# Issuing the load of image 1 from ScalarE's DMA queue instead of SyncE's

## The chip, the cores and the metric

The kernel runs on all 8 NeuronCores of one Trainium2 chip. Each core runs the same program on two of the 16 images and talks to no other core. The time of a run is the device time of the slowest core, in microseconds (us). A profiled execution has a span for each core, from its first to its last instruction; the page of the profile is that of the slowest core.

## What is computed

The input is 16 images of 256 channels and 16 by 16 pixels. Each core first normalises every pixel over its channels, runs a deformable attention over 8 by 8 patches with 4 sampled keys each (queries, a small depthwise convolution, an offset per key, sampled keys and values, a position bias from a three-layer network, a softmax) and adds the result to the image. It then runs a soft mixture of slots over the pixels of each image (dispatch softmax, a 256 to 1024 to 256 network with GELU on 1024 slots, combine softmax) and adds that too. The core of the reference, cut:

```python
x = x + _L0_conv_ref(_ln_c(x), ...)        # deformable attention
t = _to_tokens(x)
t = t + _L0_ffn_ref(_ln_t(t), ...)         # soft slots and the 256-1024-256 network
x = _from_tokens(t, x)

def _ln_c(v, eps=1e-06):
    m = jnp.mean(v, axis=1, keepdims=True)
    s = jnp.var(v, axis=1, keepdims=True)
    return (v - m) / jnp.sqrt(s + eps)
```

## The kernel before

A core holds its two images in one tile `xs`, 128 partitions by 4 blocks by 256 channels: blocks 0 and 1 are image 0, blocks 2 and 3 are image 1. All small weights come from one tensor `small` in memory, 4085 columns of 4 bytes in each of 128 rows, and are loaded in four column ranges into one tile (`small_operands` in the profile, `cols` in the code). The first range (`FOR_QUERIES`, 425 columns, 212.5 KB) holds the identity matrix that every transpose of TensorE needs, the weights of the queries and of the convolution. The second range (539.5 KB) serves the position bias, the third (521.5 KB) the sampling, the fourth (385 KB) the rest.

Every engine has its own hand-written order, and engines meet by semaphores only. The instructions that matter here:

- SyncE (SP) issues every load in one queue: image 0 (L291), image 1 (L292), the first range of `small` (L293, semaphore `early`), the second (L294), two columns of 128 words (L297), the third (L298), the slot embeddings (L299), the fourth (L300) and `w1` (L301). Later it loads `w2` and stores the four blocks of the output.
- VectorE (DVE) takes the statistics of image 0 as soon as `x_loaded` is full (L466), the variance (L472, L474), then the statistics of image 1 after `x1_loaded`. GpSimd (POOL) raises the variance to the power of minus a half (L316), and DVE writes the normalised pixels `xn_tok` (L480), image 0 before the variance of image 1.
- TensorE (PE) first runs 16 matmuls on zeros (`keep_clock(16)`, L1288), waits for `early`, and then transposes the normalised pixels of each image as they come (`normed_channels`, L1294, 4 transposes per image). The next ones are the queries (L1303), the tokens (L1313) and the offsets (L1321), again with matmuls on zeros between them.
- ScalarE (ACT) loads its GELU table with a first activation on a column of ones (`load_table`, L925), and then waits for the transposes of image 0 and writes `xn_ch` with the gains of the channels, which lie in the first range of `small` too (`normed`, L932). Its Tanh of the offsets by group is L961 (`th_g`).

Everything after that (position bias, attention, slots, the large network) is in the same hand-written orders. PE's order is a list of some 100 steps at the end of its block.

Of the kernel before, what the change touches and what calls it, by code (L numbers as in the profile page):

```python
# [31 lines left out]
TILES = TOK // P  # L32
TT = IMAGES * TILES
# [101 lines left out]
def program(nc, x, small, w1, w2, slot_embeds, out):  # L135

    TERMS = ((0, 0), (1, 0), (0, 1))
    with ExitStack() as scope:
        def sem(name):
            return scope.enter_context(nc.semaphore(name))  # L140

        def sb(name, shape, dt=F32, within=scope):
            return within.enter_context(nc.sbuf_tensor(name, shape, dt))
# [7 lines left out]
        def col(name):  # L151
            first, end = COLS[name]
            return cols[:, first:end]
# [4 lines left out]
        xs = sb("xs", [P, TT, DIM])  # L158
# [97 lines left out]
        g = type("Signals", (), {n: sem(n) for n in names.split()})  # L256
# [30 lines left out]
        with nc.Block() as block:  # L287

            @block.sync
            def _(sp):  # L290
                sp.dma_start(xs[:, 0:TILES], x[0].rearrange("t p d -> p t d")).then_inc(g.x_loaded, 16)  # L291
                sp.dma_start(xs[:, TILES:TT], x[1].rearrange("t p d -> p t d")).then_inc(g.x1_loaded, 16)  # L292
                sp.dma_start(cols[:, 0:FOR_QUERIES], small[:, 0:FOR_QUERIES]).then_inc(g.early, 16)  # L293
                sp.dma_start(cols[:, FOR_QUERIES:FOR_BIAS], small[:, FOR_QUERIES:FOR_BIAS]).then_inc(g.for_bias, 16)  # L294
                for column, name in ((b2_col, "cpb_b2"), (w3_col, "cpb_w3")):
                    lo, hi = COLS[name]
                    sp.dma_start(column[:], small[0:1, lo:hi].rearrange("o p -> p o")).then_inc(g.columns_got, 16)  # L297
                sp.dma_start(cols[:, FOR_BIAS:FOR_SAMPLES], small[:, FOR_BIAS:FOR_SAMPLES]).then_inc(g.for_samples, 16)  # L298
                sp.dma_start(se_n, slot_embeds.rearrange("(e p) d -> p e d", p=P)).then_inc(g.se_got, 16)  # L299
                sp.dma_start(cols[:, FOR_SAMPLES:LOADED], small[:, FOR_SAMPLES:LOADED]).then_inc(g.late, 16)  # L300
                sp.dma_start(w1_in, w1.rearrange("(h p) f -> p h f", p=P)).then_inc(g.w1_got, 16)  # L301

                sp.wait_ge(g.w1_split, HALVES * FF_BANKS)
                sp.dma_start(w2_in, w2.rearrange("(f p) d -> p f d", p=P)).then_inc(g.w2_got, 16)
                for n in range(TT):
                    sp.wait_ge(g.y_ready, n + 1)
                    sp.dma_start(out[n // TILES, n % TILES], xs[:, n]).then_inc(g.stored, 16)
                sp.wait_ge(g.stored, 16 * TT)
# [609 lines left out]
            def _(act):  # L918
# [3 lines left out]
                def load_table(function, i):  # L922

                    act.wait_ge(g.warm_ready, 1)
                    act.activation(warm[:, i + 1:i + 2], warm[:, 0:1], function)  # L925

                def normed(m):
                    act.wait_ge(g.xnT_ready, m + 1)
                    act.wait_ge(g.early, 16)
                    for h in range(HALVES):  # L930
                        part = slice(h * TOK, (h + 1) * TOK)
                        act.activation(xn_ch[:, m, part], ps_normed[m][:, part], ACT.Identity,  # L932
                                       bias=col("ln_b_ch")[:, h:h + 1], scale=col("ln_g_ch")[:, h:h + 1])\
                            .then_inc(g.xn_ch_ready, 1)
# [181 lines left out]
                def slot_embeds_high(n):  # L1116
# [3 lines left out]
                    copy(se_p[0][:, d, half * BANK:(half + 1) * BANK], ring_bank("seT", 0, n)[:],  # L1120
                         scale=col("gamma_slot")[:, d:d + 1]).then_inc(g.se_hi_done, 1)

                load_table(ACT.Gelu, 0)
                normed(0)
                normed(1)
# [679 lines left out]
```

## Time and profile before

| | |
|---|---|
| median of 3 runs | 196.23 us (196.13 to 196.97) |
| span of the profiled execution, slowest core (core 7) | 194.8 us |
| spans of the 8 cores | 192.8 to 194.8 us |
| PE busy | 186.6 us, 96% of the span |
| PE weight loads | 152.2 us, 78% |
| DVE, ACT, POOL busy | 95.3, 94.7, 72.0 us |
| chain that ended last | PE 89%, DMA 4%, DVE 3%, ACT 2%, issue 1% |

The busy share of PE counts the matmuls on zeros at the start as well, so it doesn't tell that PE does useful work there. The chain that ended last is the better view: it is followed back from the last instruction, and what stands in it is what the end waited for. Times in the rows are microseconds from the start of the span of the core that is named; landings are counted from the start of the issuing instruction.

### The profile page before, as it was taken

The numbers are of one execution on the slowest core, as the hardware profiler recorded it, in microseconds if no ns is written. First come the engines' busy times: TensorE is split into PE (matmuls) and PEld (weight loads), VectorE is DVE, ScalarE is ACT, GpSimd is POOL, SyncE is SP. The second block draws the span as 40 slices with busy tenths as digits, with TensorE's granted clock in tenths as the row PEclk, the third lists the DMA queues.
The fourth block names the chain that finished last, engine by engine and source line by source line (L and its number), as shares of the span: only waits on it lengthen the run. The fifth ranks groups of instructions, "written<-read, shape, count | busy, mean of one in ns | idle before, by whom it ended". The sixth has DMA issues, their size and how long they took to land.

```text
span 194.8 us, 3009 instructions; the slowest of 8 cores (192.8 to 194.8 us)
## 1 busy us (share of the span) xinstructions
PE 186.6 (96%) x1110; PEld 152.2 (78%) x1110; DVE 95.3 (49%) x204; ACT 94.7 (49%) x188; POOL 72.0 (37%) x72
## 2 busy tenths in 40 slices
PE   6798999989999999999999999999999999999994
PEld 5556464545568778998988889898889988998994
DVE  2557654587818964395275257243620522321360
ACT  3079995747426896365123548746410431312230
POOL 2212759961700007355172203240420762362500
PEclk9999999999999999999999999999999999999999
DMA  6898000000070000000000000000000000000001
GB/s 121 171 292 284 20 3 3 0 0 3 1 198 17 0 3 0 0 2 3 0 0 3 3 0 0 0 3 0 0 27 3 27 0 0 3 0 0 0 3 54
DMA packets 4350, 6.08 MB, mean 31 GB/s; under 512 B 496, under 2 KB 3696, under 8 KB 4336
## 3 DMA queue, kind: packets, MB, share of 16 engines
q1 hardware_dynamic: 4336, 5.89, 11.2%
q8 instruction: 9, 0.15, 0.3%
q14 instruction: 5, 0.04, 0.1%
HBM read 5.37 MB, written 0.52 MB: 30 GB/s over the span
## 4 chain that ended last, share of the span: by engine, by line
PE 89%; DMA 4%; DVE 3%; ACT 2%; issue 1%; SPq 0%; DVEq 0%
PE bank L1277 64%; PE bank L1398 7%; DMA small_operands<-small 4%; PE bank L1409 2%; PE bank L1486 2%; PE bank L1496 2%; PE bank L1505 2%; PE bank L1387 1%; PE bank L1288 1%; PE bank L1443 1%; PE bank L1558 1%; PE bank L1340 1%; PE bank L1303 1%; PE bank L1418 1%; ACT L978 1%
## 5 line engine op out<-in xcount | busy, mean ns | idle before, releaser
L340 POOL TENSOR_TENSOR hidden_lo<-h_f,hidden_hi 128x512 fp32r<-128x512 f32 x32 | 43.5, 1359 | 84.1 <-DVE hidden_hi L753 84.1
L1090 ACT ACTIVATE h_f<-bank,col_rec 128x512 f32<-128x512 f32 x32 | 21.8, 688 | 32.7 <-PE bank L1277 25.6
L1277 PE MATMUL bank<-comb_hi,hidden_hi 128*128 128x256 f32 x128 | 36.6, 286 | 0.0
L1277 PE MATMUL bank<-comb_lo,hidden_hi 128*128 128x256 f32 x128 | 36.2, 283 | 0.0
L1277 PE MATMUL bank<-comb_hi,hidden_lo 128*128 128x256 f32 x128 | 36.2, 283 | 0.0
L753 DVE CAST hidden_hi<-h_f 128x512 fp32r<-128x512 f32 x32 | 17.2, 537 | 35.2 <-ACT h_f L1090 19.4
L1277 PE MATMUL bank<-z_hi,disp_hi 128*128 128x512 f32 x64 | 26.1, 407 | 0.5 <-issue 0.5
L1277 PE MATMUL bank<-z_lo,disp_hi 128*128 128x512 f32 x64 | 25.2, 393 | 0.0
L1277 PE MATMUL bank<-z_hi,disp_lo 128*128 128x512 f32 x64 | 25.2, 393 | 0.0
L1277 PEld LDWEIGHTS bank<-comb_hi,hidden_lo 128*128 128x128 f32 x128 | 24.5, 191 | 0.3
L1277 PEld LDWEIGHTS bank<-comb_hi,hidden_hi 128*128 128x128 f32 x128 | 24.5, 191 | 0.3
L1277 PEld LDWEIGHTS bank<-comb_lo,hidden_hi 128*128 128x128 f32 x128 | 24.5, 192 | 0.0
L1398 PE MATMUL bank<-h,small_operands 128*128 128x512 f32 x32 | 16.8, 607 | 0.3 <-ACT h L992 0.3
L1277 PEld LDWEIGHTS bank<-z_hi,disp_hi 128*128 128x128 f32 x64 | 12.1, 188 | 3.0 <-issue 0.9
L1277 PEld LDWEIGHTS bank<-z_lo,disp_hi 128*128 128x128 f32 x64 | 12.0, 188 | 2.8
L1277 PEld LDWEIGHTS bank<-z_hi,disp_lo 128*128 128x128 f32 x64 | 12.1, 189 | 2.1
L1288 PE MATMUL bank<-blank 128*128 128x512 f32 x34 | 11.8, 496 | 1.5 <-POOL blank L397 1.5
L601 DVE TENSOR_SCALAR h<-bank,b_col 128x512 f32<-128x512 f32 x14 | 10.4, 749 | 5.0 <-PE bank L1398 4.1
L920 ACT ACTIVATE comb_hi<-bank 128x512 fp32r<-128x512 f32 x8 | 4.7, 595 | 15.7 <-PE bank L1505 15.7
L992 ACT ACTIVATE h<-bank,small_operands 128x512 f32<-128x512 f32 x16 | 10.6, 685 | 1.7 <-PE bank L1387 1.2
L1387 PE MATMUL bank<-disp_hi,cpb_w 128*128 128x512 f32 x14 | 11.1, 796 | 0.0
L1288 PEld LDWEIGHTS bank<-blank 128*128 128x128 f32 x34 | 7.8, 243 | 3.8 <-POOL blank L397 1.5
(167 smaller groups left out, 347.0 us busy)
## 6 DMA issues: line engine op xcount, KB each, us to landing
w_in<-w SPq DMA_DIRECT2D x2, 1024.0 KB, 10.9
logits<-slot_embeds SPq DMA_DIRECT2D x1, 1024.0 KB, 12.5
small_operands<-small SPq DMA_DIRECT2D x1, 539.5 KB, 8.1
small_operands<-small SPq DMA_DIRECT2D x1, 521.5 KB, 9.1
xs<-x SPq DMA_DIRECT2D x2, 256.0 KB, 3.3
out<-xs SPq DMA_DIRECT2D x4, 128.0 KB, 1.7
small_operands<-small SPq DMA_DIRECT2D x1, 385.0 KB, 13.3
small_operands<-small SPq DMA_DIRECT2D x1, 212.5 KB, 7.3
```

The costliest lines, as they stand in the source:

```text
L340: pool.tensor_tensor(lo, h_f[:, i % 2], hi.bitcast(F32), ALU.subtract).then_inc(g.h_lo_ready, 1)
L601: dve.tensor_scalar(h2[:, n % H2_BUFS], ps_h2[n % 2], b2_col[:], 0.0, ALU.add, ALU.max).then_inc(g.h2_dve_ready, 1)
L753: dve.tensor_copy(h_p[s % 2][0][:, fh * BANK:(fh + 1) * BANK], h_f[:, i % 2]).then_inc(g.h_hi_ready, 1)
L920: return act.activation(dst, src, ACT.Copy, **kw)
L992: act.activation(h1[:, n % 2], ps_pre[n % 2], ACT.Relu, bias=col("cpb_b1")).then_inc(g.h1_ready, 1)
L1090: act.activation(h_f[:, i % 2], ring_bank("up", p, i)[:], ACT.Gelu, scale=col_rec[:, p, i // 2:i // 2 + 1])\
L1277: last = pe.matmul(ps, stationary[u], moving[v], start=first and i == 0 and j == 0, stop=final and i == len(steps) - 1 and j == len(TERMS) ...
L1288: pe.matmul((ring[RING_BANKS - 1] if bank is None else bank)[:], blank[:, 0:P], blank[:], start=True, stop=True)
L1387: pe.matmul(ps_pre[n % 2], w, pos_all[:, i], start=True, stop=True).then_inc(g.pre1_ready, 1)
L1398: pe.matmul(ps, col("cpb_w2"), h1[:, n % 2], start=True, stop=True).then_inc(g.h2_ps_ready, 1)
L1409: last = pe.matmul(ps[pair * BLOCK:(pair + 1) * BLOCK], w3_pair[:], h2[:, (PAIRS * t + pair) % H2_BUFS], start=True, stop=True)
L1486: last = pe.transpose(ps[:, e * TOK + t * P:e * TOK + (t + 1) * P], logits[:, t, tile(2 * k + e)], ident)
```

## The change

The load of image 1 leaves SyncE's queue, where it stood second, and becomes the first instruction of ScalarE, ahead of its table load. Bytes, shapes, semaphore (`x1_loaded`) and the instruction that waits for it stay the same. Everything behind it on SyncE moves up by one place.

```diff
@@ SyncE's block
                 sp.dma_start(xs[:, 0:TILES], x[0].rearrange("t p d -> p t d")).then_inc(g.x_loaded, 16)
-                sp.dma_start(xs[:, TILES:TT], x[1].rearrange("t p d -> p t d")).then_inc(g.x1_loaded, 16)
                 sp.dma_start(cols[:, 0:FOR_QUERIES], small[:, 0:FOR_QUERIES]).then_inc(g.early, 16)
@@ ScalarE's block
+                act.dma_start(xs[:, TILES:TT], x[1].rearrange("t p d -> p t d")).then_inc(g.x1_loaded, 16)
                 load_table(ACT.Gelu, 0)
                 normed(0)
```

## Rows read from the trace of the kernel before

**Rows 1.** Spans and granted clock of all cores.
```profile
core 3: 192.8 us, clock 1.000
core 4: 193.8 us, clock 1.000
...
core 7: 194.8 us, clock 0.999
```

**Rows 2.** Start of core 7's last-ending chain: start us, us, what.
```profile
1.72 7.30 DMA small_operands<-small
...
9.06 0.67 PE bank L1294 x4
...
15.38 0.20 ACT th_g L961
```

**Rows 3.** Start of the same chain on core 3.
```profile
0.73 3.02 DMA xs<-x
3.75 0.02 issue
...
13.38 0.20 ACT th_g L961
```

**Rows 4.** Start of the same chain on core 4.
```profile
1.22 4.57 DMA xs<-x
5.79 0.02 issue
...
14.32 0.20 ACT th_g L961
```

**Rows 5.** Core 7's timeline, first 10 us: start, us, engine line op, [idle before].
```profile
0.72 1.28 ACT L925 ACT_TABLE_LOAD   x1 [0.72 <-PEq L1790]
0.73 0.43 SPq L291 DMA_DIRECT2D xs<-x  x1
...
1.21 0.46 SPq L292 DMA_DIRECT2D xs<-x  x1
...
2.02 0.20 ACT L925 ACTIVATE warm<-warm 128x1 f32<-128x1 f32 x1
...
3.84 0.75 DVE L466 BATCH_NORM_STATS2 stats<-xs 128x6 f32<-128x256 f32 x2 [3.84 <-DMA xs<-x]
...
4.94 1.59 SPq L300 DMA_DIRECT2D small_operands<-small  x1
...
6.57 2.69 SPq L301 DMA_DIRECT2D w_in<-w  x1
...
9.76 1.94 ACT L932 ACTIVATE xn_ch<-bank,small_operands 128x256 f32<-128x256 f32 x4 [7.54 <-PE bank L1294]
```

**Rows 6.** Issues of line 292 alone, core 7: image 1's time to landing.
```profile
L292 SPq DMA_DIRECT2D xs<-x x1: 457/457/457, 1.2 to 1.2; - x1
...
DMA to landing us min/median/max: 3.6/3.6/3.6
```

**Rows 7.** Core 7 by microsecond: PE, PEld, DVE, ACT, POOL, clock, DMA share, GB/s.
```profile
2.00:3.00 1.00, 1.00 (x4) 0.72 (x3) 0.00 (x0) 0.21 (x2) 0.00 (x0) 1.00 0.81 240
3.00:4.00 1.00, 1.00 (x4) 0.81 (x3) 0.16 (x1) 0.00 (x0) 0.00 (x0) 1.00 1.20 256
4.00:5.00 1.00, 1.00 (x4) 0.80 (x3) 0.96 (x6) 0.00 (x0) 0.00 (x0) 1.00 1.05 90
5.00:6.00 1.00, 1.00 (x4) 0.74 (x3) 0.83 (x4) 0.00 (x0) 0.70 (x1) 1.00 0.65 90
6.00:7.00 1.00, 1.00 (x5) 0.80 (x4) 0.89 (x5) 0.00 (x0) 0.00 (x0) 1.00 0.64 105
```

**Rows 8.** DMA issues, 212.5 KB range: KB and us to landing, cores 3 and 7.
```profile
small_operands<-small SPq DMA_DIRECT2D x1, 212.5 KB, 4.9
...
small_operands<-small SPq DMA_DIRECT2D x1, 212.5 KB, 7.3
```

## The prediction

> **What bounds the kernel now.** I start with the spans of the cores [rows 1]. They differ by 2.0 us, although all run the same program at a full clock, so something at the start or the end varies between cores. The chains that ended last say what. On core 7, the slowest, the chain comes from the landing of the first range of `small`: issued at 1.72, landed 7.30 us later at 9.02, and then the transposes L1294, which need the identity matrix in it [rows 2]. On core 3 it comes from image 0, landed at 3.75, over the statistics and the normalisation [rows 3]. On core 4 it comes from image 1, issued at 1.22 and landed at 5.79 [rows 4]. All of these chains meet in ACT's Tanh `th_g`, which starts at 15.38, 13.38 and 14.32. From there to the end of the span core 7 takes 194.8 - 15.38 = 179.4 us, core 3 takes 192.8 - 13.38 = 179.4 us, core 4 takes 193.8 - 14.32 = 179.5 us [rows 1 to 4]. So the time is the start of `th_g` on the slowest core plus a constant, and nothing that the loads do later changes it.
>
> That gives a small model with three terms. `th_g` starts at the latest of
> - the landing of image 0 plus 13.38 - 3.75 = 9.63 us [rows 3],
> - the landing of image 1 plus 14.32 - 5.79 = 8.53 us [rows 4],
> - the landing of the first range plus 15.38 - 9.02 = 6.36 us [rows 2].
>
> On core 7 image 0 is read from 3.84 on [rows 5], which would allow 13.5; image 1 landed at 1.21 + 3.6 = 4.8 [rows 6], which would allow 13.3; the range gives 15.4. Image 0 may therefore land 1.9 us later and image 1 2.05 us later (at 6.85) on that core without any cost, and an earlier range is worth its full amount up to 1.9 us. The question is what the change does to the landing of L293 on the slowest core.
>
> **The change part by part.** *ACT's new first instruction.* An issue of this kind takes SP 0.43 to 0.46 us [rows 5]. ACT's table load and first activation now run from 0.72 to 2.22; behind the issue they end about 0.5 us later, at 2.7. ACT then idles 7.54 us before L932 at 9.76 [rows 5]. Cost: nothing, covered by some 7 us; without that cover it would be 0.46 us.
>
> *SP's queue.* The image 1 issue goes, and every instruction behind it starts 1.72 - 1.21 = 0.51 us earlier [rows 2, 5]: the range L293 first. The later ones gain nothing, since no chain goes through them; L300 and L301 took 1.59 and 2.69 us to issue [rows 5], so SP is held back there by something other than its own work, and may give the half microsecond back at that place. Nobody waits for it.
>
> *Image 1.* Issued at about 0.72 instead of 1.21 if ACT gets through at once. It may land up to 0.49 earlier, which is hidden.
>
> *Image 0.* It loses its head start. Before, it had the DMA engines for itself for about half a microsecond; now both images move together. The trace doesn't show two queues at once, so I bound it: at best it lands as now at 3.8, at worst with the last bytes of both images, which is where image 1 lands now, 4.8 [rows 6]. I take 4.4. On core 7 all of this is under the 1.9 us of slack. On cores like core 3, where image 0 is the chain, it costs up to 1 us, but core 3 has 194.8 - 192.8 = 2.0 us to spare [rows 1]. Cost to the time: nothing; if it were to land past 5.7 on core 7 it would count in full.
>
> *The first range, the only term that counts.* Upper bound of the gain: its landing moves with its issue, 0.51 us. Lower bound: its landing is set by what goes through the DMA engines. In the microsecond from 2 to 3 they moved 240 GB/s at a share of 0.81, from 3 to 4 it was 256 GB/s at a share of 1.20, which is more than full [rows 7]; that is the 512 KB of the two images, and an issue that is half a microsecond earlier finds the engines just as occupied. What could still be won is the first microsecond at the rate of the second: (256 - 240) / 256 = 0.06 us. Behind that comes a stretch in which the engines are occupied 0.64 to 1.05 and move only 90 to 105 GB/s [rows 7]; it is there that the range waits, until 9.02. I read this as slow answers to the reads of the range, not as lack of descriptors, since later descriptors were queued all the time. This stretch starts when the images are through. On core 3 the same load took 4.9 us, on core 7 7.3 [rows 8], which shows that its length varies by more than anything the change moves. So the gain lies between 0.06 and 0.51 us, and below zero too, since the stretch can grow when the two queues mix in another way. I take 0.2, nearer to the lower end, because of the share of 1.20. The range will find image 0 out of its queue a little before image 1 is through, which is what lifts it above 0.06.
>
> The Trainium skill speaks against a larger gain ("DMA: Bandwidth & Descriptors", section "Issuing engines are not separate DMA queues"): DMAs from several engines run on the same 16 DMA engines, and issuing from more than one saves only the issuing time. By that rule the gain would be at most one issue, 0.46 us by the trace's duration; the share of 1.20 agrees.
>
> *Sum.* Core 7's `th_g` goes from 15.38 to 15.18, its span from 194.8 to 194.6. The median of the runs lies 196.23 - 194.8 = 1.4 us above the span of the profiled execution, and I keep that distance: 196.23 - 0.2 = 196.0 us. About 0.5% (1.0 us) is what a measurement of this kernel can tell from no change, so this forecast is a "same".
>
> **The rivals.**
> *The two queues take turns at issuing (no effect).* SP and ACT come free at the same moment, 0.72 and 0.73 [rows 5]. If descriptors are made for one of them at a time, the order stays image 0 (0.73 to 1.16), image 1 (to 1.6), range (from about 1.65), which is the schedule of now with 1.72. Then the change doesn't do what it says, and the time stays at 196.2. For it: SP's issues now run back to back, 0.73 + 0.43 = 1.16 to 1.21, with 0.05 between them [rows 5]. Against it: nothing in this trace, as one queue alone issues. If ACT went first, image 0 would start 0.46 later, which is in the slack. The skill's page "Perfetto Trace Analysis", section "DMA Instruction — HWDGE (DVE, Sync)", says that the descriptor generator is locked for exclusive use, and that the wait for the lock is inside the recorded duration of the instruction. No row here shows two issuers; by that rule one of the first two issues would be recorded at about 0.9 us in place of 0.44, and 196.2 would be the time.
>
> *The range overtakes image 1 (faster).* In its own queue the range has 256 KB ahead of it and no longer 512 KB. If the queue of ACT starts later or gets smaller turns than SP's, the slow stretch starts earlier by up to 256 KB at 250 GB/s [rows 7] = 1.05 us. The range then lands at about 8.0, above what image 0 allows on core 7 (13.5 against 14.35 for `th_g`), and the time is 196.23 - 1.05 = 195.2. The hard limit is image 0's path, -1.9 us, 194.3. For it: the table load stood first on ACT at 0.72 and takes 1.28 us [rows 5]; if it still goes ahead of the DMA, image 1 is issued only at 2.0, and has 2.05 us of slack. Against it: the DMA is written ahead of it, and both engines start at the same time.
>
> *Image 1 gets stuck behind the range (slower).* If packets of image 1 share DMA engines with the slow reads of the range, image 1 takes part in the stretch of 90 GB/s from 4 us on. It decides from a landing at 6.85 on core 7. Core 4 shows that this can happen in part even in one queue: image 1 took 4.57 us there, while 3.6 us on core 7 [rows 4, 6]. At the worst it lands 7.3 us after a 1.2 issue, at 8.5, which gives `th_g` at 17.0 and 1.65 us more: 197.9. It needs image 1 to be still moving at 4 us, as its tail was before (share 1.05 from 4 to 5, [rows 7]), and to lose 2 us there.
>
> **How the numbers follow.** Forecast (0.06 to 0.51 gained, or a little lost as the slow stretch varies) 0.50, time 196.0, its own range 195.6 to 196.4. Turns at issuing 0.18, 196.2. Overtaking 0.20, 195.2. Stuck 0.12, 197.9, of which a part only reaches 197.2. The first two are within 0.5% (195.25 to 197.2). Overtaking lies at the edge, so I give it 0.17 for faster and 0.03 for same; stuck gives 0.10 for slower and 0.02 for same; 0.01 of the forecast goes to either side for the variation of the landing, as cores differ by 2.4 us in it [rows 8]. Together: faster 0.18, same 0.71, slower 0.11. For 8 in 10 the range goes down past the overtaking case's 195.2 to 195.0, and up to 197.1.
>
> **What would show it right or wrong.** In the profile of the changed kernel: ACT's issue at 0.72 with 0.43 to 0.46 us and L292 (the range now) issued at 1.21 say that the queues work side by side; a duration near 0.9 on either says that they take turns. The chain of the slowest core should still begin with `small_operands<-small`, its landing at about 8.8; `th_g` minus that landing should be 6.36 and the rest 179.4. Image 0 should land at about 4.4 and image 1 before 4.8. If the chain of the slowest core begins with image 1 after 6.85, the slow rival holds; if the landing of the range is at 8.0 or before with image 1 later than 4.8, it is the fast one. The forecast is wrong altogether if the 179.4 us after `th_g` change, or if the distance between span and measured time does, as a second queue might make the work around the span longer; no row bounds that.

## The result, and the profile after

The changed kernel takes 198.45 us in the median of 5 runs (197.57 to 198.66), the kernel before beside it 196.59 us. The ratio is 1.0098, with a 95% interval of 1.0079 to 1.0118: slower by 1.9 us, where 196.0 and a range up to 197.1 were predicted. Two later measurements of the same kernel gave 1.0050 (1.0017 to 1.0083) and 1.0049 (1.0027 to 1.0071). They agree in sign, and their medians of 196.92 and 196.87 us lie inside the predicted range, so part of the first miss is the share of executions in which a core lost clock; this is told below. Executions in which the chip slowed a whole die, or that took over 1.5% more than the fastest of the same kernel, are left out of the comparisons.

The spans of the cores, to be held against [rows 1]:

```profile
core 0: 193.2 us, clock 1.000
core 1: 194.9 us, clock 1.000
core 2: 193.7 us, clock 1.000
core 3: 196.7 us, clock 0.991
core 4: 194.8 us, clock 1.000
core 5: 193.1 us, clock 1.000
core 6: 196.6 us, clock 0.991
core 7: 193.8 us, clock 1.000
```

Two things are new. In each pair (0 and 1, 2 and 3, 4 and 5, 6 and 7) one core is late and the other is not, and the two slowest cores have a mean clock below 1. Core 3, now the slowest, has this start of its chain (columns as in [rows 2]):

```profile
0.73 5.44 DMA xs<-x
6.17 0.02 issue
6.19 0.75 DVE stats L465 x2
...
10.56 0.77 PE bank L1294 x4
11.32 0.93 PE bank L1303 x4
12.26 1.58 PE bank L1288 x3
...
17.30 0.20 ACT th_g L960
```

Before, the chain of this core began with image 0 too, landed at 3.75 with `th_g` at 13.38 [rows 3]. Now image 0 lands at 6.17 and `th_g` starts at 17.30. From there to the end it is 196.7 - 17.30 = 179.4 us as before, so the whole loss lies ahead of `th_g`. Its size against core 7 of before [rows 2] is 17.30 - 15.38 = 1.92 us.

How the issues went, in the timeline of the same core (columns as in [rows 5]):

```profile
0.72 0.47 ACTq L1122 DMA_DIRECT2D xs<-x  x1
...
0.73 0.44 SPq L291 DMA_DIRECT2D xs<-x  x1
1.22 0.46 SPq L292 DMA_DIRECT2D small_operands<-small  x1
1.23 1.28 ACT L924 ACT_TABLE_LOAD   x1 [1.23 <-PEq L1790]
...
9.30 0.66 PE L1294 MATMUL bank<-small_operands,xn_tok 128*128 128x128 f32 x4 [2.44 <-DMA small_operands<-small]
```

Both queues issue at once, 0.47 and 0.44 us long, and nobody takes turns. The range is issued at 1.22, half a microsecond earlier than in [rows 2], and lands at about 9.26, just ahead of the transposes at 9.30. On the slowest core of before it landed at 9.02. On this core the earlier issue brought nothing; over the eight cores the landings spread from 6.7 to 9.3, and from 6.6 to 9.0 before.

And the same core by microsecond (columns as in [rows 7]):

```profile
2.00:3.00 1.00, 1.00 (x4) 0.72 (x3) 0.00 (x0) 0.71 (x2) 0.00 (x0) 1.00 0.52 148
3.00:4.00 1.00, 1.00 (x4) 0.81 (x3) 0.00 (x0) 0.00 (x0) 0.00 (x0) 1.00 1.25 246
4.00:5.00 1.00, 1.00 (x4) 0.77 (x4) 0.00 (x0) 0.00 (x0) 0.00 (x0) 1.00 0.78 135
...
7.00:8.00 1.00, 0.00 (x0) 0.00 (x0) 0.96 (x5) 0.00 (x0) 0.56 (x1) 1.00 0.90 260
8.00:9.00 1.00, 0.00 (x0) 0.00 (x0) 0.84 (x5) 0.00 (x0) 0.14 (x1) 1.00 1.09 273
...
10.00:12.00 2.00, 1.44 (x8) 0.60 (x8) 0.74 (x2) 1.65 (x4) 0.24 (x2) 0.85 0.95 255
12.00:14.00 2.00, 2.00 (x7) 1.07 (x7) 1.34 (x5) 1.23 (x3) 0.00 (x0) 0.50 1.01 343
14.00:16.00 2.00, 2.00 (x12) 1.11 (x11) 1.03 (x5) 0.88 (x2) 0.94 (x1) 0.79 1.03 249
```

In the microseconds from 2 to 4 core 7 of before moved 240 + 256 = 496 KB [rows 7], nearly the two images. Here it is 148 + 246 = 394 KB, and some of that may already be the range. So over 100 KB of the images are still to be moved at 4 us, when the slow stretch begins. The second thing is in the last three rows: TensorE stood idle from 6.86 to 9.30, and was then granted 0.85, 0.50 and 0.79 of its clock (0.50 is the level of 1.2 GHz). Three matmuls on zeros took 1.58 us.

The idle time ahead of the first transposes doesn't decide alone which core falls. In the same execution core 4 stood idle 2.00 us there and kept its clock. Core 6 stood idle only 0.60 us there, and 1.15 us ahead of the transposes of image 1, and fell (first core 4, then core 6, columns as in [rows 5] and [rows 7]):

```profile
9.01 0.66 PE L1294 MATMUL bank<-small_operands,xn_tok 128*128 128x128 f32 x4 [2.00 <-DMA small_operands<-small]
...
10.00:12.00 2.00, 2.00 (x11) 1.16 (x11) 0.75 (x5) 1.74 (x4) 0.19 (x1) 1.00 1.01 352
```

```profile
8.68 0.67 PE L1294 MATMUL bank<-small_operands,xn_tok 128*128 128x128 f32 x4 [0.60 <-DVE xn_tok L479]
...
10.00:12.00 2.00, 1.50 (x8) 0.84 (x8) 0.73 (x2) 0.83 (x2) 0.19 (x1) 0.65 0.94 293
```

What separates them in the profiles of the changed kernel is when the transposes of image 1 start: at 10.49 to 10.66 on the four cores that fell, by 10.28 on all that didn't. Of the other versions some cores kept the clock with later ones, up to 11.26, and one lost it at 10.37, so this is no rule.

### The profile page after: what moved, and what is told of

Same layout as the page of the kernel before. It is cut to its first block, busy times and chain, and to the rows that moved or that the text cites. A ratio compares the mean times of both kernels' runs of the same rounds, so it can differ in the third digit from the quotient of the medians.

```text
span 196.7 us, 3009 instructions; the slowest of 8 cores (193.1 to 196.7 us)
## 1 busy us (share of the span) xinstructions
PE 187.0 (95%) x1110; PEld 151.7 (77%) x1110; DVE 95.3 (48%) x204; ACT 94.8 (48%) x188; POOL 72.0 (37%) x72
## 4 chain that ended last, share of the span: by engine, by line
PE 89%; DVE 4%; DMA 3%; ACT 1%; issue 1%; POOL 1%; DVEq 0%
PE bank L1277 63%; PE bank L1398 7%; DMA xs<-x 3%; PE bank L1409 2%; PE bank L1486 2%; PE bank L1505 2%; PE bank L1496 2%; PE bank L1288 1%; PE bank L1387 1%; PE bank L1303 1%; PE bank L1443 1%; PE bank L1558 1%; PE bank L1340 1%; POOL rstd L315 1%; PE bank L1418 1%
```

## The experiments

The theories. The matmuls on zeros ahead of the first transposes are called fills here. **A**: the images side by side delay image 0, and the reads of the range behind them catch their tail; a late TensorE falls to the lower clock and pays again. **C**: the range is at fault, as it is issued half a microsecond earlier. Others stand with their runs.

**More fills in the changed kernel.**

```diff
-                keep_clock(16)
+                keep_clock(22)
```

> The changed kernel, with 22 instead of 16 matmuls on zeros ahead of the first transpose. Theory A (late image plus clock): of the 1.9 us that the slowest core lost, some 1.5 us is TensorE running at 1.2 GHz from 12 to 14.4 us, after it had stood idle from 6.9 to 9.3 us. With six more fills that idle time is gone: granted clock 1.00 on all cores, the path from image 0's landing to th_g back at 9.6 us, the slowest span near 195.2, median about 197.0. Rival B (the landing alone, the clock only a companion): the time stays at 198.4, whatever the clock. A cost that would show as well: where the range lands early, six fills of 0.37 us could hold up the first transposes, at most 1 us on the fast cores, which are not the slowest.

Ratio 1.0071 (1.0037 to 1.0106), median 197.84. In the profiled execution every core kept 1.00 up to 30 us; image 0 landed at 6.35 on core 1 and `th_g` came at 15.98, 9.63 later, the undisturbed length. But the fills held the first transposes to 8.2 to 9.2 us on all cores, and cores 2 and 3 lost clock far behind the start (180.3 and 180.5 us from `th_g` to the end). So the length of the path came out as expected, the total did not (197.0 was expected), and the run doesn't tell how much of the loss was the clock's.

**The same in the kernel before.**

```diff
-                keep_clock(16)
+                keep_clock(22)
```

> The kernel before, with 22 instead of 16 matmuls on zeros. Control for the run with 22 in the changed kernel. Theory A: before the change no core fell to the lower clock, so more fills win nothing, 196.2 to 196.6; on cores whose range lands early they may hold up the transposes. If it gets faster by 0.5 us or more, the gain of fills is not the changed kernel's own.

Ratio 1.0029 (0.9991 to 1.0067): nothing gained, as expected, but the median of 197.07 is above the expected 196.6. `th_g` came at 14.6 to 15.8. Cores 0 and 1 ended 181.2 and 181.3 us after `th_g`, with 0.99 of the clock in the rest of the kernel, which the change doesn't touch.

**Image 1 behind ScalarE's table load.**

```diff
-                act.dma_start(xs[:, TILES:TT], x[1]...).then_inc(g.x1_loaded, 16)
                 load_table(ACT.Gelu, 0)
+                act.dma_start(xs[:, TILES:TT], x[1]...).then_inc(g.x1_loaded, 16)
```

> The changed kernel, with the load of image 1 behind ScalarE's table load and first activation, so that it is issued at about 2.2 us and not at 0.72. Theory A (image 0 is late because image 1 moves beside it): image 0 lands at 3.8 again on all cores, image 1 at about 5.5 to 7, the range first at 8 to 9; slowest span 193.5 to 195, median 195.0 to 196.5. Rival C (image 0 is late because the slow reads of the range are issued half a microsecond earlier behind it): the range is issued at 1.22 here too, so image 0 lands at 5 or later on some cores and the median stays above 197.5.

Ratio 1.0019 (0.9989 to 1.0050). The issue didn't go where I had put it. In the timeline of core 6:

```profile
0.72 1.28 ACT L924 ACT_TABLE_LOAD   x1 [0.72 <-PEq L1790]
0.73 0.42 SPq L291 DMA_DIRECT2D xs<-x  x1
0.86 0.42 ACTq L1123 DMA_DIRECT2D xs<-x  x1
...
4.81 0.75 DVE L465 BATCH_NORM_STATS2 stats<-xs 128x6 f32<-128x256 f32 x2 [4.81 <-DMA xs<-x]
```

It went out at 0.86, while the table load was still running. Only 0.13 us of lead for image 0, and it was read at 3.5 to 4.8 on all cores in place of 4.0 to 6.2. The delay passed to image 1 (7.1 on core 1), which has slack. The range was issued at 1.2 as in the changed kernel: C by itself is out as the cause of image 0's delay. The expected median of 195.0 to 196.5 was missed, at 197.15: image 1 was late on core 1 (`th_g` at 15.40), and cores 1 to 3 took 179.9 to 180.6 us from `th_g` to the end, more than the 179.4 of before, with clock lost far behind the start. As the two images still moved side by side, this run doesn't test A in the form that was expected.

**Both images in one load, one queue.**

```diff
-                sp.dma_start(xs[:, 0:TILES], x[0]...).then_inc(g.x_loaded, 16)
-                sp.dma_start(xs[:, TILES:TT], x[1]...).then_inc(g.x1_loaded, 16)
+                sp.dma_start(xs[:], x.rearrange("m t p d -> p (m t) d")).then_inc(g.x_loaded, 16)
@@ VectorE's block
-                                dve.wait_ge((g.x_loaded, g.x1_loaded)[m], 16)
+                                dve.wait_ge(g.x_loaded, 16)
```

> The kernel before, with both images in one DMA on SyncE's queue (512 KB), image 0 is waited for by that one. The range is issued at 1.2 as in the changed kernel, but there is one queue. Theory D (two queues cost more than the bytes): both images land when the second landed before, 4.8, th_g by the images' path at 14.4, under the range's path; the median stays at 196.0 to 196.6. Rival E (image 0 pays just for the bytes of image 1 beside it): image 0 lands at 5.4 to 6.2 on some cores here as well, and the median is at 197.5 or more with a lower clock on some core.

Ratio 1.0127 (1.0040 to 1.0215), from three executions of 197.84 to 200.50. Theory D falls: with a single queue the images landed at 6.77 on core 3 and at 4.3 to 6.1 on the others, and core 3 was granted 0.73 of the clock from 10 to 12 us and 0.50 from 12 to 16. So a late landing needs no second queue; 512 KB asked for at 0.73 are enough. (Image 0 can't be read here before both images are through, so its own delay doesn't show apart.) The microsecond from 2 to 3 of each core's span shows the start, on cores 4 and 5 (columns as in [rows 7]), first before, then in the changed kernel, then with one load:

```profile
2.00:3.00 1.00, 1.00 (x4) 0.71 (x4) 0.00 (x0) 0.21 (x2) 0.00 (x0) 1.00 0.85 245
...
2.00:3.00 1.00, 1.00 (x4) 0.71 (x3) 0.00 (x0) 0.21 (x2) 0.00 (x0) 1.00 0.83 247
```

```profile
2.00:3.00 1.00, 1.00 (x4) 0.71 (x3) 0.00 (x0) 0.71 (x2) 0.00 (x0) 1.00 0.50 135
...
2.00:3.00 1.00, 1.00 (x4) 0.71 (x3) 0.00 (x0) 0.71 (x2) 0.00 (x0) 1.00 0.82 272
```

```profile
2.00:3.00 1.00, 1.00 (x4) 0.71 (x3) 0.00 (x0) 0.21 (x2) 0.00 (x0) 1.00 0.49 122
...
2.00:3.00 1.00, 1.00 (x4) 0.71 (x3) 0.00 (x0) 0.21 (x2) 0.00 (x0) 1.00 0.80 269
```

Before, the two move the same. With 512 KB asked for at once, one of them gets half. It was so in all four pairs with one load (98 to 134 against 246 to 270 GB/s), and in the three profiles of the changed kernel core 4 was the half one once and the full one twice. It is not bound to a core.

**The range and all the rest held until both images have landed.**

```diff
+                sp.wait_ge(g.x_loaded, 16)
+                sp.wait_ge(g.x1_loaded, 16)
                 sp.dma_start(cols[:, 0:FOR_QUERIES], small[:, 0:FOR_QUERIES]).then_inc(g.early, 16)
```

> The changed kernel, where SyncE waits until both images have landed before it issues the range and all the rest. One look, for the landings alone. Theory A (the two images slow each other): image 0 still lands at 5 to 6.2 us on one core of each pair (0 and 1, 2 and 3, 4 and 5, 6 and 7), image 1 at 6 to 7. Theory F (the tail of the images is caught by the slow reads of the range behind them, the core's own or its neighbour's, and would be through by 4 us without them): both images land by 4.8 on all cores. Under both the range lands later, 8 to 12, and the kernel is slower than the changed one by 1 to 4 us.

The landings speak for F, although image 1 on core 7 landed at 5.2 and not by 4.8. The DMA issues of core 7, the worst of the eight:

```profile
xs<-x ACTq DMA_DIRECT2D x1, 256.0 KB, 4.5
xs<-x SPq DMA_DIRECT2D x1, 256.0 KB, 4.0
small_operands<-small SPq DMA_DIRECT2D x1, 212.5 KB, 4.5
```

Image 0 lands 3.2 to 4.0 us after its issue on all cores (5.4 on core 3 of the changed kernel), image 1 3.4 to 4.5 (6.3). The pairs still start unequally, 153 and 237 GB/s from 2 to 3 us on cores 0 and 1, but without reads of the range there is nothing to be caught in. So the delay has two parts: side by side, image 0 is read at 3.9 to 4.8 in place of 3.5 to 4.1; the reads behind the images make 6.2 of that. Which of them isn't told here, as the wait holds back everything that SyncE loads later. The time of this kernel, 198.3 in its one execution and so no slower than the changed one, comes from the range, which lands at 7.6 to 9.8 (2.7 to 4.6 us after its own issue), and from a mean clock of 0.991 on core 7.

**The range ahead of image 1, in two ways.** With one queue:

```diff
-                sp.dma_start(xs[:, TILES:TT], x[1]...).then_inc(g.x1_loaded, 16)
                 sp.dma_start(cols[:, 0:FOR_QUERIES], small[:, 0:FOR_QUERIES]).then_inc(g.early, 16)
+                sp.dma_start(xs[:, TILES:TT], x[1]...).then_inc(g.x1_loaded, 16)
```

> The kernel before with one queue, order image 0, range, image 1. Theory F (what stands behind the range waits for its slow reads): image 0 at 3.5 to 3.9, range at 6 to 7.5, image 1 at 7 to 8.5 on the worst core, which by image 1's path (8.53 us to th_g) is 15.5 to 17: median 196.5 to 198.5. If image 1 lands before 6.85 everywhere, order alone is worth up to 1 us: median 195.3.

Ratio 1.0159 (1.0133 to 1.0186). Image 0 was read at 3.5 to 4.0, the range landed 4.3 to 5.7 us after its issue at 1.2, and image 1 at 7.2 to 8.3. Order alone doesn't help; what stands behind the range pays. In the microsecond from 3 to 4 core 1 moved 105 GB/s, where it was 287 before: the slow stretch begins with the range. The median of 199.13 is above the expected 198.5; four cores also fell to the lower clock, which the expectation didn't count. With ScalarE's queue:

```diff
+                act.wait_ge(g.blank_done, 1)
                 act.dma_start(xs[:, TILES:TT], x[1]...).then_inc(g.x1_loaded, 16)
```

> The changed kernel, where ScalarE waits for the memset of the zeros (done at about 1.45 us) before it issues image 1, so image 0 and the range (1.21) are both ahead. A delay of only 0.13 us had image 0 back at 3.5 to 4.8. Theory A: image 0 now lands at 3.5 to 4.0 on all cores, as with one queue; the range at 6 to 7.5, about 1 us earlier than in the kernel before on its worst core; image 1 at 5.5 to 7.5, its slack ends at 6.85. Median 195.3 to 196.8, no core at the lower clock by an idle TensorE. Rival G (image 1 gets caught behind the range's slow reads): image 1 lands past 7.5 on some core, median 197 or more.

Ratio 1.0281 (1.0218 to 1.0343), with 200.66 to 202.56 us, where theory A was given 195.3 to 196.8. Image 0 is read at 3.6 to 3.8, the range lands by 6.8, image 1 at 1.48 + 7.51 = 8.99 on core 0: rival G. Its own queue doesn't save image 1 from the reads of the range. Core 0 then, from 10 to 14 us:

```profile
10.00:12.00 2.00, 1.09 (x4) 0.71 (x4) 1.15 (x7) 0.65 (x2) 0.90 (x2) 0.52 1.00 338
12.00:14.00 2.00, 1.95 (x8) 0.97 (x8) 0.31 (x1) 1.18 (x3) 0.00 (x0) 0.50 1.02 298
```

**The range on ScalarE's queue.**

```diff
-                sp.dma_start(cols[:, 0:FOR_QUERIES], small[:, 0:FOR_QUERIES]).then_inc(g.early, 16)
+                act.dma_start(cols[:, 0:FOR_QUERIES], small[:, 0:FOR_QUERIES]).then_inc(g.early, 16)
                 load_table(ACT.Gelu, 0)
```

> The kernel before, with the range and not image 1 as ScalarE's first instruction; both images stay on SyncE. If an early start of the slow reads helps, the range lands at 5 to 6.5, no longer the bound, and images at 4.5 to 5.5: median 194.8 to 196. If the slow reads hold up whatever shares the DMA engines with them (as theory F has it), image 0 lands at 5 to 6 and the median is at 197 to 198.5, like the changed kernel.

Ratio 1.0224 (1.0203 to 1.0245), median 200.45. Image 0 landed 5.4 to 6.6 us after its issue on every core, not on one of each pair, and image 1 at up to 8.4. The range did gain: 5.2 to 6.4 us after an issue at 0.72 it had landed by 7.2, where it was 9.0. The images lost more: the median is above both ranges that were expected, and five cores fell to the lower clock. Reads of the range beside an image delay it.

**The two images swapped between the queues.**

```diff
-                sp.dma_start(xs[:, 0:TILES], x[0]...).then_inc(g.x_loaded, 16)
+                act.dma_start(xs[:, 0:TILES], x[0]...).then_inc(g.x_loaded, 16)
                 load_table(ACT.Gelu, 0)
```

> The kernel before with image 0 on ScalarE's queue (first instruction) and image 1 on SyncE's, ahead of the range. The same bytes side by side, but image 0 has nothing behind it in its own queue and goes out at the same moment. If the place in the queue decides (the queue of the range serves the range when its image is through), image 0 and 1 share the delay differently: image 1 lands at 5 to 6, image 0 at 6 to 7 as image 1 does in the changed kernel, median 198.5 to 200. If only the bytes side by side count, it is like the changed kernel: 197.5 to 198.7.

Ratio 1.0171 (1.0136 to 1.0206), median 199.84. The place decides: on core 1 the image on ScalarE's queue took 6.1 us and the one on SyncE's 4.4, where it was 6.5 and 4.5 in the changed kernel. The image that the range doesn't follow in its own queue lands later. Probably the range takes over the turns of the queue whose image is through; no row shows the turns.

**The second range held until image 1 has landed**, in the changed kernel and in the one before:

```diff
+                sp.wait_ge(g.x1_loaded, 16)
                 sp.dma_start(cols[:, FOR_QUERIES:FOR_BIAS], small[:, FOR_QUERIES:FOR_BIAS]).then_inc(g.for_bias, 16)
```

> The changed kernel with the same wait: image 1 on ScalarE's queue, the range at 1.21, the second range only when image 1 has landed. Tells which reads catch the tail of the images. If it is the second range: both images land by 4.8 as when everything was held, median 195 to 196. If it is the range itself, that starts at 1.21 here as in the changed kernel: image 0 still at 5 to 6.2 and image 1 at 6 to 7 on one core of each pair, median 197.5 to 199, with a lower clock on some core.

Ratio 1.0060 (1.0028 to 1.0092). The wait holds back all that stands behind the second range too. Image 0 was still read at 5.5 on cores 1, 2 and 4, so the range alone catches it. No core in this profile went past 5.5, where it was 6.2, which hints that the loads behind the range add to it. The ratio doesn't tell: the median was 197.07, under the expected 197.5 to 199, and the changed kernel beside it had 196.92.

> The kernel before (one queue), where SyncE waits for image 1's landing (about 4.8) before it issues the second range (539.5 KB) and what follows. With the range alone behind the images it landed 2.7 to 4.6 us after its issue in the run that held it back. Theory H (the range is slow since the second range moves beside it): the range lands at 5.5 to 7.0 in place of 6.6 to 9.0, th_g is set by the images' path at 13.3 to 13.8, slowest span 193.3, median 194.6 to 195.3. Against it (the first touch of these rows is slow by itself): range at 6.6 to 9.0 still, median 196.0 to 196.6. If the second range lands too late for the bias weights (it landed at 10.3, is first waited for on the chain at about 12.6), some of the gain is lost.

Ratio 0.9947 (0.9930 to 0.9965), median 195.36, where 194.6 to 195.3 was expected. The range landed 4.3 to 5.4 us after its issue, in place of 4.9 to 7.3 [rows 8], and all spans came to 192.8 to 193.3. (The figure of 2.7 to 4.6 us in the expectation is from the run that held everything; there the second range followed at once, and what was out of the way were the images.) Repeated:

> The kernel before with the second range held until image 1 has landed, once more, for its interval. Spans 192.8 to 193.3 on all cores in the first look, all set by the images' path. If that stands: ratio 0.992 to 0.997, median 195.2 to 195.6. If it was a good draw of the landings: 0.997 or more.

Ratio 0.9962 (0.9948 to 0.9976), median 195.32. Core 7, again the slowest, begins with image 1 and has nothing of the range on its chain:

```profile
1.20 4.36 DMA xs<-x
5.56 0.02 issue
...
13.90 0.20 ACT th_g L962
```

Theory H holds, for the second range together with what stands behind it. This version beats both kernels, by 0.9 us against the one before. All eight cores end within 0.5 us of each other, the slowest by the images' path.

**The changed kernel again, twice, with no edit.**

> The changed kernel once more, beside the others on one chip, for its landings core by core. Theory F and the clock: image 0 late (over 5 us) on one core of most pairs, the slowest core at the lower clock between 10 and 15 us if TensorE stood idle for over 2 us before its first transposes; median 197.5 to 198.7, ratio 1.008 to 1.012.

> The changed kernel, once more, as the partner of the run with 19 fills. Two measurements gave 1.0098 and 1.0050; they differ in how many executions had a core at the lower clock (4 of 5, 3 of 10). Expected: ratio 1.005 to 1.010, executions with a core below a mean clock of 0.993 at 198.3 or more, the others at 196.3 to 197.6.

Ratios 1.0050, where 1.008 to 1.012 was expected, and 1.0049, just under the expected 1.005. With the first measurement there are 26 executions. In 8 of them a core had a mean clock of 0.991, and they took 198.26 to 198.94 us. The other 18 took 196.25 to 197.57, median 196.85. Nothing lies between. In the first measurement 4 of 5 were of the upper kind, later 4 of 21; that is enough to explain why 1.0098 became 1.005. Why the shares differ stays open. Among 38 executions of the kernel before in the last two comparisons, none had a core below 0.998.

**Three more fills in the changed kernel.**

```diff
-                keep_clock(16)
+                keep_clock(19)
```

> The changed kernel with 19 instead of 16 matmuls on zeros, beside the changed kernel on the same chip. 22 of them kept the clock up at the start but held the first transposes until 9 us on every core. Three more end at about 8 us, before a late range or image. Theory A (image 0's delay and the lower clock each have a part): no stretch at 0.5 between 10 and 15 us, rest of the path as in the changed kernel; 1.0 to 1.5 us less than the changed kernel in those of its executions that fell to the lower clock, the same in the others; median 196.8 to 197.4, ratio 1.003 to 1.006. Theory B (the clock has no part): as the changed kernel.

Ratio 1.0064 (1.0032 to 1.0096): no gain. Two of 7 executions had a core at 0.990 and 0.991 all the same and took 198.28 and 198.59 us, so fills of this number don't prevent it, and the 1.0 to 1.5 us that theory A promised for such executions weren't won. But its profile gives a twin for core 3 of the changed kernel. Core 1 here:

```profile
0.73 5.56 DMA xs<-x
6.29 0.02 issue
...
10.68 0.76 PE bank L1294 x4
11.44 0.58 PE bank L1303 x4
12.02 0.90 PE bank L1288 x3
...
15.92 0.20 ACT th_g L960
```

Image 0 lands 0.12 us later than on core 3 there, the transposes of image 1 start 0.12 later, and the clock is 1.00 throughout. `th_g` comes at 15.92 and not at 17.30. Corrected by the 0.12 us, the lower clock cost 17.30 - 15.92 + 0.12 = 1.50 us. Core 6 of the changed kernel, which fell in the same execution, gives about the same without a twin: image 0 landed at 6.10 and `th_g` came at 17.16, which is 17.16 - 6.10 - 9.63 = 1.43 us late.

## Why the prediction was wrong, step by step

The image 0 term of the model of `th_g` held where the clock was 1.00: on core 2 of the changed kernel image 0 landed at 4.69 and `th_g` came at 14.32, 9.63 us later as forecast. The image 1 term was some 0.2 us too long: on core 1 image 1 landed at 7.21 and `th_g` came at 15.50, 8.29 us later and not 8.53. The 179.4 us behind it held on every core of the changed kernel. ScalarE's issue cost nothing, and SyncE's range went out at 1.22, as predicted. That they might take turns is refuted by 0.47 and 0.44 us side by side. The Trainium skill's page "Perfetto Trace Analysis", section "DMA Instruction — HWDGE (DVE, Sync)", has the descriptor generator locked for one user and the wait inside the recorded duration. These rows show no such wait.

**The step that failed is image 0.** I put it at 4.4, "at worst with the last bytes of both images", 4.8. That took the rate of before, 240 and 256 GB/s, as given. The rate of one core of each pair about halves when both images are asked for at 0.73. The images' tail then meets the reads of the range, and image 0 lands at 6.17, past the 5.7 at which it was to count. With nothing behind the images it landed by 4.75 on all cores, so the bound of 4.8 would have held but for those reads. By 9.63 us that gives 15.80, so 15.80 - 15.38 = 0.42 us of loss. The range, landed at 9.26, would have given 15.62 on this core, so image 0 was ahead of it by only 0.18 us; on core 6 it was clear (15.73 against 8.22 + 6.36 = 14.58). The 0.42 us agree in size with the executions that kept their clock: 196.85 against 196.2 to 196.6 of before.

**The term that was missing is the clock.** On core 3 `th_g` came 1.50 us later than 15.80. 0.42 + 1.50 = 1.92 us, the whole difference of the spans. The idle time of TensorE ahead of its first transposes stood in the trace of before (7.84 to 9.06 on core 7, clock still 1.00), and I didn't price what follows from it. The price when a core falls is measured. What makes one fall stays open: in the three profiles of the changed kernel the four that fell had image 0 at 5.64 to 6.27, but two others with 5.74 and 5.88 kept their clock.

**The range's gain** of 0.2 us can be neither confirmed nor denied. In the first profile the latest landing was 9.26, a loss of 0.24, inside the spread that I named but not in the sum; in the two repeats it was 8.36 and 8.55. The mean over the eight cores was 7.93 before, and 7.90, 7.19 and 7.49 in the three profiles of the changed kernel. It didn't matter for the time, since on the slowest core of each of the three an image came last.

**The rivals.** Stuck behind the range was the right mechanism, at 0.12 and 197.9 us, but I saw only image 1 in danger; it did land late (0.72 + 6.49 = 7.21 on core 1). Image 0 decided on the slowest core here and in one of the two repeats; in the other image 1 did (landed at 7.46 on core 5), as the rival has it. Overtaking, at 0.20, had it the wrong way round: the two runs that put the range ahead of image 1 cost 1.6% and 2.8%. My reading that the slow stretch starts when the images are through was wrong in cause. It starts with the range's own reads, as the run with the range ahead of image 1 shows, and the loads behind it make it longer, as the held version shows.

The Trainium skill's rule ("DMA: Bandwidth & Descriptors", section "Issuing engines are not separate DMA queues"), that a second issuing engine saves only issuing time, agrees as a limit to the gain. The cost of 0.5 to 1.0% is what the runs add to it.

## What to carry to other kernels

A load that is issued earlier can delay the one that is needed first; before moving it to a second queue, ask which transfer loses its head start, and what slow reads come right behind. Here holding back loads that nobody needs yet (the second range and those behind it) was worth 0.9 us, and issuing one earlier cost 0.6 to 1.9. Where TensorE waits for such a load, the delay can be paid twice, in the wait and in the clock after it.

## What the runs showed of the hardware that was not expected

- Of two neighbouring cores that each ask for 512 KB at 0.73 us of their spans, one starts at about half the rate: 122 and 269 GB/s from 2 to 3 us with one load, 135 and 272 with two queues, while 256 KB and then 256 KB half a microsecond later give 245 and 247. The sum falls from 492 to 391. Each core's time counts from its own start, so no row tells how the two microseconds lie to each other. The Trainium skill ("DMA: Bandwidth & Descriptors", section "Specifications") gives 716 GB/s for the memory that two cores share; the measured sums are well below, so that bound alone doesn't explain it. What they wait for stays open.
- The range, 212.5 KB in rows of 1.7 KB, took 4.9 to 7.3 us with the images ahead and the second range behind, 4.3 to 5.5 with the second range and all behind it held, 2.7 to 4.6 without the images. Its reads delayed what ran beside them in another queue of the same core as well as in the same one.
- A DMA that stands behind an activation on ScalarE's queue doesn't wait for it: it was issued at 0.86 us, while the table load ran from 0.72 to 2.00.
- TensorE, idle from 6.9 to 9.3 us and then at work again, was granted 1.2 GHz from 12 to 14 us. In the twin with three more fills it was idle only from 8.7 to 9.3 and kept 2.4 GHz. But a core that was idle from 7.0 to 9.0 kept it too, and one that was idle for 0.60 and then 1.15 us fell, so the length of one idle stretch doesn't tell.
